# A selective scan's products with C on the vector engine in place of GpSimd

**Profile.** The page is one execution under the profiler, slowest core; times in us unless marked ns, Lnnn a source line. Parts: engine busy times, 40 slices in busy tenths (PEclk is TensorE's granted clock), DMA queues, the critical chain, the costliest instruction groups (busy, mean ns, idle before and its releaser), DMA issues. The chain is left out here.

```text
span 2812.6 us, 31833 instructions
## 1 busy us (share of the span) xinstructions
PE 2246.1 (80%) x8079; PEld 1162.3 (41%) x8080; DVE 1592.5 (57%) x2487; ACT 954.8 (34%) x2343; POOL 925.0 (33%) x854
## 2 busy tenths in 40 slices
PE   2676779889898889889978889998899834888870
PEld 0232234444444444445434444443455522445440
DVE  3298875778667667774865777667544420111116
ACT  1243323333455243333723333455233311222210
POOL 0377732536512155544223536512200022000006
PEclk8677689999989989998999999989999967999995
DMA  7133411233332113333212233331100046411127
GB/s 272 73 131 123 146 60 69 83 112 135 116 125 77 69 53 113 112 124 138 99 39 69 83 112 135 124 118 69 59 31 30 1 169 227 144 58 54 52 65 223
DMA packets 109567, 287.74 MB, mean 102 GB/s; under 512 B 14016, under 2 KB 15552, under 8 KB 107216
## 3 DMA queue, kind: packets, MB, share of 16 engines
q1 hardware_dynamic: 104272, 269.00, 27.5%
q0 software_dynamic: 5120, 16.78, 1.8%
HBM read 242.86 MB, written 42.88 MB: 102 GB/s over the span
## 5 line engine op out<-in xcount | busy, mean ns | idle before, releaser
L1432 POOL TENSOR_TENSOR hc<-st,bcr 128x512 f32<-128x512 f32 x256 | 349.7, 1366 | 675.1 <-DVE st L1117 528.0
L1117 DVE TENSOR_TENSOR_SCAN st<-dA,dBu 128x512 f32<-128x512 f32 x256 | 374.2, 1462 | 30.3 <-DVE dBu L1112 0.4
L494 PE MATMUL ps<-hc,ident 128*128 128x512 f32 x512 | 309.7, 699 | 101.5 <-POOL hc L1432 77.1
L456 PE MATMUL ps<-wring,xT 128*128 128x512 f32 x768 | 344.1, 598 | 2.0 <-ACT xT L912 2.0
L456 PE MATMUL ps<-wring,attnT 128*128 128x512 f32 x640 | 281.6, 596 | 10.0 <-DVE attnT L1140 6.3
L1112 DVE TENSOR_TENSOR dBu<-du,bcr 128x512 f32<-128x512 f32 x256 | 214.2, 837 | 59.4 <-POOL du L1419 37.7
L832 ACT ACTIVATE dA<-dtv,a_neg 128x512 f32<-128x512 f32 x256 | 182.5, 720 | 155.6 <-POOL du L1419 95.0
L1785 DVE TENSOR_TENSOR hmid<-gact,ps 128x352 f32<-128x352 f32 x39 | 20.3, 522 | 378.0 <-ACT gact L1713 318.9
L451 PE MATMUL ps<-ident,prob 128*128 128x128 f32 x1280 | 202.1, 287 | 33.4 <-ACT turned L986 28.2
L456 PEld LDWEIGHTS ps<-wring,xT 128*128 128x128 f32 x768 | 144.6, 192 | 182.4 <-issue 179.6
L676 PE MATMUL ps<-kv,qT 128*128 128x512 f32 (+3 forms) x512 | 183.3, 479 | 35.0 <-ACT prob L957 33.5
(11 more groups left out here) (192 smaller groups left out, 3431.1 us busy)
## 6 DMA issues: line engine op xcount, KB each, us to landing
bcr<-bc_scratch SPq DMA_DIRECT2D x256, 512.0 KB, 3.6
wring<-in_qw SPq DMA_DIRECT2D x16, 1024.0 KB, 5.1
wring<-in_ow SPq DMA_DIRECT2D x16, 1024.0 KB, 6.1
wgu<-in_wgu SPq DMA_DIRECT2D x8, 1408.0 KB, 6.7
slot_scratch<-x SPq DMA_DIRECT2D x1, 9984.0 KB, 32.3
xin<-slot_scratch SPq DMA_DIRECT2D x39, 256.0 KB, 2.6
y_scratch<-yo SPq DMA_DIRECT2D x39, 256.0 KB, 2.0
wring<-in_kvw SPq DMA_DIRECT2D x8, 1024.0 KB, 8.5
```

The lines of the kernel that those rows point to most:

```text
L456: last = mm(dst, lhs(k), rhs(k), start=(k == 0), stop=(k == n - 1))
L494: ya_ps.by(mm(ps[:, 7, :], ident[:], hc[:, i % RING, :], start=(n == 0), stop=(n == NS - 1)))
L1117: scan_ok.by(nc.vector.tensor_tensor_scan(st[:, i % RING, :], dA[:, i % AHEAD, :], dBu[:, i % 2, :], 0.0, ALU.mult, ALU.add))
L1432: hc_ok.by(tt(hc[:, i % RING, :], st[:, i % RING, :], bcr[:, i % RING, 1, :], ALU.mult))
```

**Old kernel.**

| | before |
|---|---|
| median of 3 runs | 2810.88 us (2809.93 to 2812.23) |
| the profiled execution | 2814.49 us, span 2812.6 us |
| TensorE busy | 2246.1 us (80%) |
| vector engine busy | 1592.5 us (57%) |
| ScalarE busy | 954.8 us (34%) |
| GpSimd busy | 925.0 us (33%) |

**Computes.**

```python
def step(state, inp):
    d, b, c, u = inp
    dA = jnp.exp(d[..., None] * A)
    state = state * dA + (d * u)[..., None] * b[:, None, :]
    y = jnp.einsum('bdn,bn->bd', state, c)
    return (state, y)
...
x = _layernorm(x + _L0_attn_ref(x, ...))
x = _layernorm(x + _L0_xattn_ref(ctx_1024, x, ...))    # the mixer
x = _layernorm(x + _L0_ffn_ref(x, ...))                # second attention and experts
```

**Patch.** The product `hc` is issued by the vector engine right after the scan of the next step, the last one ahead of the last `finish`. GpSimd's slot keeps only the pieces of its chain; every second piece waits for the scan of its step.

```diff
@@ -1097,7 +1097,15 @@
                     step(nc.vector.reciprocal(z2b[:], z2b[:]))
                     z_ok.by(tt(zb[:], z2b[:], zb[:], ALU.mult))
 
+                def product(i):
+                    wait1(scan_ok, i + 1)
+                    if i >= RING:
+                        wait1(ya_ps, i - RING + 1)
+                    hc_ok.by(tt(hc[:, i % RING, :], st[:, i % RING, :], bcr[:, i % RING, 1, :], ALU.mult))
+
                 def finish(c):
+                    if c == NC - 1:
+                        product(STEPS - 1)
                     wait1(ya_ps, NS * (c + 1))
                     wait1(dug_ok, c + 1)
                     y_fin.by(stt(uc[:, c, :], uc[:, c, :], dskip[:, c:c + 1], ps[:, 7, :], ALU.mult, ALU.add))
@@ -1116,6 +1124,8 @@
                         wait1(hc_ok, i - RING + 1)
                     scan_ok.by(nc.vector.tensor_tensor_scan(st[:, i % RING, :], dA[:, i % AHEAD, :], dBu[:, i % 2, :], 0.0,
                                                             ALU.mult, ALU.add))
+                    if i:
+                        product(i - 1)
                     if n == 0 and c + 1 < NC:
                         absolute(c + 1)
                     if n == 3 and c + 1 < NC:
@@ -1425,14 +1435,11 @@
                     if i is None:
                         return
                     c, n = divmod(i, NS)
-                    pool.wait_ge(bc_in[i % RING], r * (16 * per_row(RING, i)) + 16 * uses(RING, i))
-                    wait1(scan_ok, i + 1)
-                    if i >= RING:
-                        wait1(ya_ps, i - RING + 1)
-                    hc_ok.by(tt(hc[:, i % RING, :], st[:, i % RING, :], bcr[:, i % RING, 1, :], ALU.mult))
                     if c + 1 < NC:
                         for k in range(CHAIN + 1):
                             if chain_slot(k) == n:
+                                if k % 2 == 0:
+                                    wait1(scan_ok, i + 1)
                                 chain(c + 1, k)
 
                 return chain, slot
```

**Estimate beforehand.** The vector engine was taken to set the first row's pace, with room beside TensorE in later rows. About +20 us there and 1 us for each of three later rows gave +22 us: 2833 us, 8 in 10 between 2795 and 2870.

**Effect.** Run time went up by 3.5%.

The change takes 2909.35 us (median of 4 runs, 2907.51 to 2911.13) against 2810.4 us before in the same rounds: ratio 1.0352, interval 1.0334 to 1.037, 99 us slower. The profiled execution spans 2909.3 us, before 2812.6 us.

The account below looks back on a forecast made before the run.

Parts of the forecast that it names:

- The direction: Whole kernel: the change makes it slower, chance 0.66; within 0.2% 0.10.
- the one for the three later rows: Later rows: 0.5 us a step added, 31 us a row, nearly all in idle time; 1 us a row allowed.
- The first row, forecast at +20 us: First row: 44 us of products added, 13 us given back, some 10 us less waiting for broadcast rows.
- its case for a faster kernel: GpSimd's products cause all 0.39 us and as much in attention; later rows gain 10 us each; about 2785 us; faster: 0.24.
- Nearly all in idle time: Later rows, second attention: vector engine busy 212 of 300 us, so it has room for most of the 31 us a row.
- What GpSimd gives back: Every step's scan and dBu: half of the 0.39 us lost to GpSimd working at the same time returns, 0.2 us a step.
- The rows: First row: some 10 of the vector engine's 15.5 us of waits for broadcast rows return, as products no longer queue behind the chain.

**Why the prediction was wrong.**

The forecast was 2833 us, 23 slower; the change took 2909.35 us, 99 slower. The direction held, the size did not, and the terms went wrong in opposite ways. The step that failed is the one for the three later rows: of 31 us added to each, 1 us was to come through, the rest was to vanish in the vector engine's idle time. Each second attention grew by 28.8 us and each later first attention by 4.5 us. The first row, forecast at +20 us, became 4.7 us shorter. So the direction held by luck: nearly all of the forecast's loss lay in the row that gained. (The forecast's own terms add up to 21 for the first row and 24 in all, not 20 and 22; that changes nothing here.)

**The main cause was not in the sum.** The change does not only give the products to the vector engine, it issues each one behind the scan of the *next* step. TensorE adds a product in a fixed place of its own order, and the product now comes one step before that place instead of two. The vector engine's attention work between two steps now lies ahead of the product, and TensorE waits for it: in the second attention of row 0 its waits for hc rose from 10.4 to 32.6 us. The prediction named hc only in its case for a faster kernel, where TensorE would get it earlier. With the same products on the vector engine, but the add one step later and one more buffer for hc, the kernel took 2854.32 us and a second attention 369.6 us instead of 388.8. So 19.2 of the 28.8 us by which each of these stages grew come from that lateness, 58 us over the three rows. Delaying GpSimd's products by one step in the kernel before, with no work moved, cost 193 us.

**A second piece of the same cause lies at the stage border.** The last product of the second attention waited 36 us for a scan of the next stage, the DMA queue stood still behind it, and the vector engine then waited 6.31 us for its rows. With that one product of each later row made right behind its own scan the kernel took 2885.45 us, and each later first attention 131.5 us instead of 138.1: another 20 us over three rows. The two repairs act in different stages, 58 + 20 = 78 of the 99 us; they were not run together. (The second leaves the later first attentions 2.1 us shorter than in the kernel before, so it gives back more than the change had cost there.)

**"Nearly all in idle time" was wrong.** The prediction read 212 busy of 300 us as room for the vector engine in the second attention, and let 1 us a row come through. (Its window, 480 to 780 us, reaches 16 us past the stage; in the stage itself, 404 to 764 us, the share is 72% as well.) With one more multiplication of 0.70 us behind each scan in the kernel before, that stage grew by 22.3 us, nearly three quarters of the 44 x 0.70 = 31 us that were added. Part of this is not the vector engine's time: GpSimd's products became 162 ns longer beside it, and TensorE waited 5.7 us more for them in row 0. But against a kernel with no products at all, those on the vector engine with the later add cost 21.1 us in that stage too, of 30 us.

The share is a mean over time in which TensorE waits for the vector engine and time in which the vector engine waits for TensorE. That an extra operation mostly lands in the first kind is argued from TensorE's waits for the vector engine's copies (`turned`), which grew from 1.1 to 7.6 us with the extra multiplication and to 8.1 us with the later add. In the change, with the lateness taken out by the later add, 9.6 us a row remained; not all of it is load, as in row 0 that kernel also waits longer for the end of a channel group (`finish`), which it issues later too (2.5 us), and for the broadcast rows (3.8 us).

**What GpSimd gives back was set too low.** The prediction returned 0.2 us a step from the scan and dBu and expected the first row 20 us longer; it became 4.7 us shorter. The vector engine's 64 products took 42.5 us there, yet its busy time grew by 4.1 us only. The scans came down by 21.8 us, 0.34 us a step, while dBu stayed as it was (56.3 and 57.1 us). Another 10.7 us came from an operation that the sum did not have: the attention's scaling of its maxima, two numbers a partition, fell from 569 to 212 ns. So the prediction's case for a faster kernel, in which the attention's own vector operations gain too and a product is nearly paid for, came true in the first row. Leaving the products out on both engines shortens that row by 49 us against the kernel before and by 44 against the change, so there GpSimd's products had cost as much as the vector engine's do, and slightly more: 49 / 64 = 0.77 us a step.

The slowing is seen in single operations: a scan of 1.22 us took 2.07 us when GpSimd's multiplication, begun 0.68 us earlier, had 0.99 us still to run. The page "SBUF — State Buffer" of the Trainium skill states, under "Who interferes with whom", that a vector instruction with two SBUF inputs contends with a GpSimd instruction that reads SBUF, and that the order of issue decides which of them blocks. By that rule the trace agrees, with 0.85 us lost of the 0.99 us to run. The order is borne out where each product was issued right behind its own scan: begun up to 0.06 us behind a GpSimd operation the product took 1.75 to 1.78 us, begun up to 0.05 us ahead of one 0.69 us.

**The rows.** The prediction returned 10 of 15.5 us of the first row's waits for the broadcast rows; 8.3 us of them stayed, so 7.2 came back. Over the whole kernel these waits grew, 15.5 to 40.2 us, since the buffer of a row in `bcr` is free only once the late product is made. With the one product at the border moved they came to 15.3 us, and with each product right behind its own scan the trace has none.

**What to carry to other kernels.**

When an operation moves to another engine, follow its result: in which slot of the producer it now comes, in which slot of the consumer it is asked for, and what lies between in either order. A step that is moved "one behind" must have its consumer moved one behind too, with one more buffer, and its last instance flushed ahead of a stage border. Idle time that is averaged over a stage is no proof of room: one dummy operation of the same cost in the kernel before tells the price in one run, with what it does to the other engines in it.

**What was not expected of the hardware.**

- A few hundredths of a microsecond in the start decided which of two operations lost. Issued right behind their own scan, 54 of 256 products began 0.04 to 0.06 us behind a GpSimd operation that waited for the same scan, and took 1.75 to 1.78 us, the GpSimd operation 1.26. Another 24 began 0.03 to 0.05 us ahead of a GpSimd operation and took 0.69 us; where that was one of the softplus chain (18 of them) it took 1.77 us. Issued a step later, 69 products began 0.16 to 0.17 us ahead of a GpSimd operation that the scan before them had released, and took 0.66 to 0.67 us; the mean of all was 673 ns instead of 919.
- A tiny vector operation can lose as much as a large one: the scaling of 128x2 numbers took 169 to 1078 ns in the first row, 569 ns in the mean, beside GpSimd's products, and 212 ns in the mean without them.
- GpSimd's 256 products, 350 us of busy time on an engine that was 33% busy, weighed 97 us: leaving them out, on either engine, gave 2713.78 us against 2811.15. In the first row they cost 49 us, and the vector engine's 0.67 us products in their place 44 us.
- One wait in the queue that issues the DMAs held all that came after it: the store of the tokens that follows it went out 36 us after the end of the stage (822.3 against 786.1 us), in the kernel before 7 us after it (770.9 against 764.2 us).
